# Four transformer layers on eight cores: biases as one-hot matrix products, one division per half, another start, other zero products

### What does this kernel compute?

```python
mod = silu(time_emb) @ Wmod + bmod
sh1, sc1, sh2, sc2, sh3, sc3 = split(mod, 6)
h = ln(x, ln1_w, ln1_b) * (1 + sc1) + sh1
q, k, v = split(h @ Wqkv + bqkv, 3)
x = x + attn(q, k, v) @ Wos + bos
h = ln(x, ln2_w, ln2_b) * (1 + sc2) + sh2
x = x + attn(h @ Wq + bq, context @ Wk + bk, context @ Wv + bv) @ Woc + boc
h = ln(x, ln3_w, ln3_b) * (1 + sc3) + sh3
x = x + gelu(h @ W1 + b1) @ W2 + b2       # layer 1: (h @ W1a + b1a) * gelu(h @ W1b + b1b)
```

### What does the change do?

Biases of q, k, v, the context projection and the feed-forward's first layer are added in PSUM by TensorE: the last 64 columns of `vec` are turned once into rows (`Ba00`, high part in rows 0 to 63, low part in rows 64 to 127), and a one-hot column of `select` picks a row in one more matmul ahead of each 128-column product. ScalarE and VectorE then work on whole banks, where they went in pieces of 128 columns with a bias each. The output bias is one product where it was two. In layers 2 and 3 the four groups of weighed heads of a half share one bank, and are divided by one reciprocal and one multiplication. At the start, `cond` arrives as one row of 1 KB and is spread over the partitions by a matmul with ones; the first modulation sums are four multiplications with accumulation; the identity and the vectors are issued by ScalarE; the first chunk's low part is made half by GpSimd and half by VectorE; the memset of `keys_c` comes first. The `slot_free` semaphores go, and SyncE waits for the readers' own. Before the first projection TensorE has 4, 10 and 14 products of zeros where it had 8; in the order there are 81 of them where there were 119. All four order texts are new.

```diff
-IDLE_FIRST = 8
-FIRST_CHUNKS = 5
+IDLE_EARLY, IDLE_FIRST, IDLE_LAST = 4, 10, 14
+CONST_CHUNKS = 5
...
+            def bias_of_rows(o, bias, j):
+
+                r = bias_row(bias) + j
+                nc.tensor.matmul(o, vec_rows[:], select[:, r:r + 1].to_broadcast([P, o.shape[1]]), start=True, stop=False)
...
                 for j in range(many):
+                    if bias:
+                        bias_of_rows(bank(name)[:, j * n:(j + 1) * n], bias, first + j)
                     for k in range(DT):
...
-                    for part in range(2):
-                        nc.tensor.matmul(out_view(st, tok), select[:, st.index:st.index + 1].to_broadcast([ROWS, P]),
-                                         bias16[:, part], start=part == 0,
-                                         stop=False)
+                    pe.wait_ge(select_made, 1)
+                    nc.tensor.matmul(out_view(st, tok), select[:, st.index:st.index + 1].to_broadcast([P, P]), bias16[:],
+                                     start=True, stop=False)
...
+            pe.wait_ge(zeros_set, 1)
+            keep_clock(OUT_BANK, IDLE_EARLY, 0)
+            pe.wait_ge(ones_set, 1)
+            pe.wait_ge(cond_in, 16)
+            nc.tensor.matmul(cond_all, ones_row[:], cond_row[:], start=True, stop=True).then_inc(cond_spread, 1)
+            keep_clock(OUT_BANK, IDLE_FIRST, 0)
             pe.wait_ge(ident_in, 16)
             for tok in range(TT):
                 turn_hidden(STAGES[0], tok)
-            pe.wait_ge(zeros_set, 1)
-            keep_clock(OUT_BANK, IDLE_FIRST, 0)
+            keep_clock(OUT_BANK, IDLE_LAST, 0)
...
                 func = ACT.Gelu_apprx_tanh if st.layer == 2 else ACT.Gelu
-                for j in range(4):
-                    cut = slice(j * P, (j + 1) * P)
-                    last = nc.scalar.activation(bank(name)[:, cut], bank(name)[:, cut], func,
-                                                bias=col(f"ff_b1_{st.layer}", 4 * i + j))
-                last.then_inc(act_made, 1)
+                nc.scalar.activation(bank(name)[:], bank(name)[:], func).then_inc(act_made, 1)
...
-                dve.wait_ge(product_made, made(name))
-                nc.vector.reciprocal(recips[:, n % 2], heads_view(st, j, tok)[:, :, st.dh]).then_inc(recip_made, 1)
+                w, n_heads = [j] if st.big else range(4), 4 if st.big else H
+                dve.wait_ge(product_made, max(made(name_of("W", st, i, tok)) for i in w))
+                o, r = heads_view(st, j, tok), recips[:, n % 2, 0:n_heads]
+                nc.vector.reciprocal(r, o[:, :, st.dh]).then_inc(recip_made, 1)
                 dve.wait_ge(recip_made, n)
...
+            def first_sums():
+
+                c = MOD_CHUNKS[0]
+                dve.wait_ge(cond_copied, 1)
+                dve.wait_ge(chunk_in[slot_of(c)], chunk_arrived(c))
+                for j in range(4):
+                    s = staged(c)[:, j * D:(j + 1) * D]
+                    nc.vector.scalar_tensor_tensor(s, s, 1.0, cond[:, 0], ALU.mult, ALU.mult,
+                                                   accum_out=first_mods[:, j:j + 1]).then_inc(mod_reduced_first, 1)
```

More of the change, by code:

```diff
@@ L206, in plan_products @@
 def plan_products():
-    products, places, rounds, count = {}, {}, [0] * BANKS, 0
+    products, places, shared, rounds, count = {}, {}, {}, [0] * BANKS, 0
     for name, found in [("Ha00", [0, 1]), ("Ha01", [2, 3])] + PE_ORDER:
@@ L218, in plan_products @@
             continue
+        if name[0] == "W" and not parsed(name)[1].big:
+            _, st, _, tok = parsed(name)
+            count += 1
+            for b in found:
+                rounds[b] += 1
+                shared[st.index, tok] = (b, rounds[b])
+            products[name, 0], places[name, 0] = count, shared[st.index, tok]
+            continue
         for k, b in enumerate(found):
@@ L226 @@
 PRODUCTS, PLACES = plan_products()
+TAKERS = {name for name, found in PE_ORDER if found}
 def positions(order, kinds, before=()):
@@ L401, in build @@
         chunk_in = [sem(f"chunk_in{i}") for i in range(SLOTS)]
-        slot_free = [sem(f"slot_free{i}") for i in range(SLOTS)]
         rows_in, rows_high, rows_split = sem("rows_in"), sem("rows_high"), sem("rows_split")
@@ L532, in heads_view @@
         def heads_view(st, j, tok):
-            return bank(name_of("W", st, j, tok))[:, 0:4 * (st.dh + 1)].rearrange("p (h e) -> p h e", h=4)
+            n = 4 if st.big else H
+            return bank(name_of("W", st, j, tok))[:, 0:n * (st.dh + 1)].rearrange("p (h e) -> p h e", h=n)
         def out_name(st, tok):
@@ L689, in turn_context, with turn_vectors, bias_of_columns, wait_biases @@
                 last.then_inc(product_made, 1)
-            def tiles(name, w, src, rows_k, many, n, cut):
+            def turn_vectors(name):
+                pe.wait_ge(vectors_doubled, 1)
                 wait_bank(name)
+                nc.tensor.transpose(bank(name)[:, 0:P], vec_twice[:], ident[:]).then_inc(product_made, 1)
+            def bias_of_rows(o, bias, j):
+                r = bias_row(bias) + j
+                nc.tensor.matmul(o, vec_rows[:], select[:, r:r + 1].to_broadcast([P, o.shape[1]]), start=True, stop=False)
+            def bias_of_columns(o, bias, j):
+                r = bias_row(bias) + j
+                nc.tensor.matmul(o, select[:, r:r + 1].to_broadcast([P, o.shape[0]]), vec_rows[:], start=True, stop=False)
+            def wait_biases():
+                wait_taken(pe, "Ba00")
+                pe.wait_ge(select_made, 1)
+            def tiles(name, w, src, rows_k, many, n, cut, bias=None, first=0):
+                wait_bank(name)
+                if bias:
+                    wait_biases()
                 for j in range(many):
+                    if bias:
+                        bias_of_rows(bank(name)[:, j * n:(j + 1) * n], bias, first + j)
                     for k in range(DT):
@@ L697, in tiles @@
                                        [w[p][0:rows_k, k, j * P:(j + 1) * P] for p in range(2)],
-                                       [src[p][0:rows_k, k, cut] for p in range(2)], k == 0, k == DT - 1)
+                                       [src[p][0:rows_k, k, cut] for p in range(2)], k == 0 and not bias, k == DT - 1)
                 last.then_inc(product_made, 1)
@@ L705, in project_hidden @@
                 wait_weights(st, of, i)
+                bias, first = bias_of(st, of) if of in "qk" else f"ff_b1_{st.layer}", 4 * i + (FT if of == "gate" else 0)
                 tiles(name, weights(st, of, i), [hidden[:, p] for p in range(2)], P, 4 if st.kind == "ff" or st.big else 2,
-                      P, tok_cut(tok))
+                      P, tok_cut(tok), bias, first)
             def project_context(name, of):
@@ L736, in project_values @@
                 wait_weights(st, "v", i)
-                w = weights(st, "v", i)
+                w, bias, rows_n = weights(st, "v", i), bias_of(st, "v"), cut.stop - cut.start
                 wait_bank(name)
-                for k in range(DT):
-                    last = product(bank(name)[0:cut.stop - cut.start, 0:(512 if st.big else D)],
-                                   [src[p][0:rows_k, k, cut] for p in range(2)],
-                                   [w[p][0:rows_k, k] for p in range(2)], k == 0, k == DT - 1)
+                if bias:
+                    wait_biases()
+                n = 512 if st.big else P if bias else D
+                for j in range(DT if bias else 1):
+                    o, at = bank(name)[0:rows_n, j * n:(j + 1) * n], slice(j * n, (j + 1) * n)
+                    if bias:
+                        bias_of_columns(o, bias, j)
+                    for k in range(DT):
+                        last = product(o, [src[p][0:rows_k, k, cut] for p in range(2)],
+                                       [w[p][0:rows_k, k, at] for p in range(2)], k == 0 and not bias, k == DT - 1)
                 last.then_inc(product_made, 1)
@@ L851, in weigh_values @@
                     ring = turned_index(st, u, tok) % TURNED
+                    to = o[:, x if st.big else h]
                     if st.kind == "cross":
-                        last = product(o[:, x], [turned[0:M, ring, p, at * P:(at + 1) * P] for p in range(2)],
+                        last = product(to, [turned[0:M, ring, p, at * P:(at + 1) * P] for p in range(2)],
                                        [values_c[st.big][0:M, p, h, 0:e] for p in range(2)], True, True)
@@ L857, in weigh_values @@
                         i = 2 * at + kt
-                        last = product(o[:, x], [turned[:, ring, p, i * P:(i + 1) * P] for p in range(2)],
+                        last = product(to, [turned[:, ring, p, i * P:(i + 1) * P] for p in range(2)],
                                        [values[st.big][:, p, kt, h, 0:e] for p in range(2)], kt == 0, kt == TT - 1)
@@ L864, in turn_heads @@
                 name = name_of("R", st, m, tok)
-                for j in [m] if st.big else range(4):
```

(138 more changed lines are left out.)

288 lines of the change are left out of this document (150 added, 138 removed).

### What does the profiler show before the change?

How to read it: one execution, slowest core, us unless ns; L and a number is a source line. 1 busy time by engine, 2 the same in 40 slices (tenths; PEclk the granted TensorE clock), 3 DMA queues, 4 the chain that set the end, 5 groups by cost and what they waited for, 6 DMA issues and landing times.

```text
span 371.0 us, 11276 instructions; the slowest of 8 cores (366.9 to 371.0 us)
## 1 busy us (share of the span) xinstructions
PE 339.0 (91%) x4221; PEld 255.0 (69%) x4221; DVE 313.7 (85%) x744; ACT 290.1 (78%) x729; POOL 174.1 (47%) x132
## 2 busy tenths in 40 slices
PE   0699888999999999899999999998999979998997
PEld 0376656767797897687888985556657745665675
DVE  4899999999998668999899688999886679987853
ACT  1566999868999999897796667988888769958864
POOL 2479987997687686930521320007327510050030
PEclk9999999999999999999999999999999989999999
DMA  5983767459254545341071102003311510000000
GB/s 149 319 253 124 226 181 212 126 176 310 80 152 139 171 121 167 113 121 54 3 242 23 52 2 59 3 2 94 86 53 58 178 52 3 2 3 2 3 0 30
DMA packets 11781, 38.41 MB, mean 104 GB/s; under 512 B 1303, under 2 KB 2768, under 8 KB 11728
## 3 DMA queue, kind: packets, MB, share of 16 engines
q1 hardware_dynamic: 11728, 37.69, 32.9%
HBM read 37.42 MB, written 0.26 MB: 102 GB/s over the span
## 4 chain that ended last, share of the span: by engine, by line
PE 52%; DVE 24%; ACT 9%; issue 6%; DMA 5%; POOL 3%; DVEq 0%; SPq 0%; ACTq 0%; POOLq 0%
PE bank L593 12%; PE bank L595 11%; PE bank L594 11%; PE bank L826 6%; DVE turned L1168 5%; ACT probs L1074 5%; DVE neg_max L1360 4%; PE bank L673 2%; PE bank L795 2%; PE bank L870 2%; DMA cond<-in_cond 2%; DMA staging<-in_w 2%; PE bank L883 1%; DMA staging<-in_mod_w 1%; PE bank L754 1%
## 5 line engine op out<-in xcount | busy, mean ns | idle before, releaser
L1074 ACT ACTIVATE probs<-bank,neg_max 128x256 f32<-128x256 f32 (+1 forms) x256 | 83.6, 422 | 9.8 <-DVE neg_max L1360 7.8
L1563 POOL TENSOR_TENSOR rstd<-var_eps,minus_half 128x1 f32<-128x1 f32 x24 | 13.2, 552 | 142.9 <-DVE var_eps L1180 142.5
L1168 DVE TENSOR_TENSOR turned<-bank,turned 128x512 f16<-128x512 f32 (+1 forms) x96 | 63.6, 681 | 2.6 <-ACT turned L1086 2.0
L826 PE MATMUL bank<-ident,probs 128*128 128x128 f32 (+1 forms) x384 | 57.3, 280 | 6.3 <-ACT probs L1074 2.8
L1086 ACT CAST turned<-bank 128x512 f16<-128x512 f32 (+1 forms) x96 | 55.7, 601 | 5.3 <-PE bank L826 3.7
L1360 DVE TENSOR_REDUCE neg_max<-bank 128x2 f32<-128x512 f32 (+1 forms) x96 | 56.5, 611 | 2.6 <-PE bank L795 2.1
L826 PEld LDWEIGHTS bank<-ident,probs 128*128 128x128 f32 (+1 forms) x384 | 41.4, 143 | 19.8 <-ACT probs L1074 10.1
L1541 POOL TENSOR_TENSOR self_w<-staging,self_w 128x1024 f16<-128x1024 f32 x18 | 38.9, 2162 | 19.0 <-ACT self_w L942 18.1
L1541 POOL TENSOR_TENSOR cross_w<-staging,cross_w 128x1024 f16<-128x1024 f32 (+1 forms) x21 | 43.8, 2085 | 4.8 <-ACT cross_w L942 3.1
L1541 POOL TENSOR_TENSOR ff_w<-staging,ff_w 128x1024 f16<-128x1024 f32 x18 | 38.4, 2132 | 3.9 <-ACT ff_w L942 3.2
L673 PE MATMUL bank<-zeros 128*128 128x512 f16 x127 | 37.3, 398 | 0.1
(11 more groups left out here) (207 smaller groups left out, 1100.5 us busy)
## 6 DMA issues: line engine op xcount, KB each, us to landing
staging<-in_w SPq DMA_DIRECT2D x58, 512.0 KB, 4.7
staging<-in_mod_w SPq DMA_DIRECT2D x11, 512.0 KB, 4.5
x<-in_x SPq DMA_DIRECT2D x1, 256.0 KB, 3.5
staging<-in_w SPq DMA_DIRECT2D x1, 256.0 KB, 4.3
out_dram<-x SPq DMA_DIRECT2D x2, 128.0 KB, 1.7
cond<-in_cond SPq DMA_DIRECT2D x1, 128.0 KB, 6.1
cos_t<-in_cos_t SPq DMA_DIRECT2D x1, 128.0 KB, 7.4
sin_t<-in_sin_t SPq DMA_DIRECT2D x1, 128.0 KB, 8.5
```

The source lines that it names most:

```text
L826: last = nc.tensor.transpose(bank(name)[0:n, i * P:(i + 1) * P], probs[:, ring, i * n:(i + 1) * n], ident[:])
L1074: last = nc.scalar.activation(probs[:, n % PROBS, r * w:(r + 1) * w], bank(name, k)[:, r * w:(r + 1) * w], ACT.Exp, bias=neg_max[:, m % 4, ...
L1168: return nc.vector.tensor_tensor(o, src, high, ALU.subtract)
```

### How fast was the old version?

| what | value |
| --- | --- |
| time, median of 3 runs | 374.01 us (373.66 to 374.67) |
| the profiled execution's own time, and its span | 372.86 us, 371.0 us |
| spans of the eight cores | 366.9 to 371.0 us |
| busy: TensorE, VectorE, ScalarE, GpSimd | 339.0, 313.7, 290.1, 174.1 us |
| chain that ended last | TensorE 52%, VectorE 24%, ScalarE 9%, issue 6%, DMA 5%, GpSimd 3% |
| matmuls of zeros (line 673) | 127, 37.3 us busy, 398 ns mean |
| read from HBM | 37.42 MB, 102 GB/s over the span |

### Faster or slower?

Run time stayed within half a per cent, down by 0.36%.

The changed kernel took 372.63 us (median of 17 runs) against 373.96 us for the kernel before (median of 17 runs beside them): ratio 0.9964, 95% interval 0.9947 to 0.9981. It is 0.4% faster, where 2.5% were forecast.

A forecast was written before the change was run, and what follows sets the result against it. The start was taken as bound by `cond` and VectorE, then weight chunk 0; in layer 3 no engine is full and they wait in turn. Sum: 374.0 - 3.5 (start) - 3 (feed-forwards) - 4 (VectorE) + 1 (TensorE) = 364.5 us, range 359 to 370.

The forecast's parts named there:

- the strongest way to a slower kernel: Layers 2 and 3: with 38 zero products fewer TensorE's clock drops in stretches, 10 us more, giving 376 us; slower 0.06.
- the addition to 128x2 at the kernel's start: Start, before the first projection: one addition takes 1.98 us, counted within VectorE's sums and gains up to 14.8 us.
- the shorter steps of VectorE: Attentions of layers 2 and 3: fewer reciprocals and multiplications, whole-bank low parts; a third of 12 us counted, 4 us gained.
- the feed-forwards: Four layers, layer 1's gates included: whole-bank gelus cut each group's latency by about 0.5 us or more; about 3 us gained.
- The term of the one-hot products against the missing zeros: TensorE: some 90 more short products, 4.5 us of streaming, more than paid for by 38 fewer zeros; 1 us cost counted.
- The start: Before the first projection: `cond` lands some 4 us earlier, projection at about 13.3 instead of 16.9 us; 3.5 us gained.

### Why was the forecast wrong?

The main cause: the change's new orders put VectorE's placing of keys (copies of the keys under a mask, which TensorE needs for its scores) beside GpSimd's long passes, and what that cost in waits and in TensorE's clock ate most of the gain. With one name moved back in GpSimd's order (the multiplication of modulation chunk m3.1, from 223 us to about 254), and all the rest of the change kept, the kernel took 0.985 of the time of the kernel before (interval 0.9807 to 0.9892), where the change as it stood took 0.9964. That is some 368.4 us, inside the forecast range of 359 to 370. The mean core went from 367.9 to 364.8 us, and to 362.9 when the keys of the next stage were placed early as well; in the kernel before it takes 370.0.

Point by point:

- The step that failed: the forecast's sum has no term for waits that the new orders make, and none for the clock. It named the lower clock only as the strongest way to a slower kernel (38 zero products fewer in the order, so the lower level in layers 2 and 3, 10 us more) and gave that a chance of 0.06. What the runs showed: the lower level came on all eight cores at 230 us, on half of them at 260 and on half at 305. By the line through 128 core spans the missing clock makes an estimated 4.2 us of a mean core (367.9 against 363.7 at full clock), of which the kernel before, at a mean clock of 0.996, would have some 1.0 as well; the slowest core, whose time counts, had a mean clock of 0.974 where all cores had 0.983. And the reason was another than forecast. Ten more zeros in the wait took the dip at 230 away, but so did the removal of TensorE's 1.9 us wait with the zeros still missing, and that gained more: stage g took 39.6 us against 41.1.
- The forecast read the addition to 128x2 at the kernel's start, 1.98 us, as VectorE's own cost. It was a wait: GpSimd's pass of 2.15 us began 0.20 us before it and ended 0.02 us before its end, and on the four cores where that pass begins later the same addition takes 0.16 us. The same meeting, later in the kernel, is what the forecast left out.
- In the attentions of layers 2 and 3 the forecast counted 4 us for the shorter steps of VectorE. That was too low, once the waits and dips are out of the way. Stage k fell from 22.3 to 19.1 us in the change itself, stage j from 38.3 to 36.9 in runs where most cores have no dip in it, stage g from 39.7 to 36.8 with m3.1 back and the keys placed early, and h gained nothing: some 7 us. In the change as it stood g lost 3.8 and k, j gained 4.0, so the four came to 0.
- For the feed-forwards the forecast counted 3 us of gain; they cost 2.0 (stages c, f, i and l). The gelus were priced right, twelve passes of 586 ns, and stages i and l gained 0.7 and 0.4. But stage f was full on TensorE before the change, 17.20 us of 17.20, so a shorter ScalarE could bring nothing there and its 32 one-hot products of biases (31 more products in all) had to cost their full streaming. Successive 128-column matmuls start about 0.055 us apart at the upper clock (19.72, 19.77 and 19.83 us on core 5 of the kernel before), which makes 1.7 us as an estimate; measured, with the wait for the modulation chunk out of the way, were 1.9 (19.2 against 17.3). The wait itself, which the forecast hadn't either, made the other 1.0: moving VectorE's sum three steps later took stage f from 20.2 to 19.2.
- The term of the one-hot products against the missing zeros (1 us of cost in all) is thus mis-sized: stage f alone paid 1.7 to 1.9 us, and it had no zeros in the kernel before that could pay for them. TensorE also got 123 more products other than zeros (4217 against 4094), not some 90. What the missing zeros gave back elsewhere, no run isolates.
- The start was to gain 3.5 us. It brought 1.4 at the first projection (14.8 us against 16.2, medians of the cores) and nothing at the end of stage a (81.1 against 80.6). The row of 1 KB did come early, and on core 3 the first gains were ready at 10.1 us and the projection began at 13.0, as forecast. On the other seven the gains came at 11.3 to 12.0, and on five of them the first weight chunk at 10.7 to 11.7 (median of the eight cores 10.9, in the kernel before 11.6). Stage a is about 2 us longer from its first projection on; why is open. With the start held back by 2.9 us the mean core took 0.9 us longer, or 1.4 at equal clock, so a third to a half of what is gained at the start stays to the end, as an estimate.
- Stage b gained 3.4 us that no step had named; no run isolates it.

The Trainium skill, page "SBUF — State Buffer", section "SBUF: two separate sides", says that VectorE, when its instruction runs in a two-port mode or has two inputs in the on-chip memory SBUF, and GpSimd share a pair of ports as an exclusive lock: the one that starts first holds it for a whole instruction, and the other blocks fully. The trace agrees: a pass of VectorE from SBUF to SBUF that takes 348 ns elsewhere took 2010 ns, from 223.78 to 225.79 us, and so ended 0.15 us after GpSimd's pass of 2.36 us that had begun before it, and it took at most 355 ns once that pass was elsewhere. A VectorE pass of 0.41 us that reads a PSUM bank kept its length beside the same GpSimd pass. In which mode the placing runs, no run shows.

### What carries over to other kernels?

When the order of a kernel's work is made anew, look in the trace for instructions whose longest time is several times their median: here two of twelve passes of the key placing, 4 us in sum, pointed to the cause. Keep VectorE's copies from SBUF to SBUF that TensorE waits for clear of GpSimd's long passes, and let those passes go where VectorE reads PSUM (0.41 us beside such a pass, as elsewhere). And price extra matmuls by the stage they fall in: in one where TensorE was full they cost all of their streaming (31 products, 1.7 to 1.9 us), whatever was taken out of another.

### What did the runs show of the hardware?

- In the changed kernel a wait of TensorE of 1.8 to 2.4 us ahead of stage g's scores was followed on all eight cores by the lower clock (granted 0.5), for 6.8 us (core 3) to 10.2 us (core 4). On core 3 TensorE was busy 3.08 us of the five that hold the wait. It isn't followed each time: in the runs with only a sum moved and with only the start held back the same wait (1.6 to 2.3 us) came before a dip on seven and on six of eight cores. Where the wait was at most 0.6 us, filled by zeros or made short, none of 28 cores fell there.
- A second wait of 1.7 to 1.8 us, near 258, was followed by a dip on four to eight of eight cores, by run, and was gone together with the dips when the keys were placed early.
- The fall comes after the wait, once TensorE is full again (on core 3 the wait ends at 227.8 and the clock falls at 229.7), so the profile shows it as a busy stretch with few matmuls: 23 on core 3 in 230 to 235, where the kernel before has 30 and the run with m3.1 moved back 48.
- Cores with the same program end up to 7 us apart in one execution (364.2 to 371.0), with a granted clock of 0.991 at 364.2 and 0.972 at 371.0. By a straight line through the 128 core spans (2.4 us for each 0.01 of clock) that difference in clock makes some 4.6 of the 6.8 us. A change that makes dips rarer on the mean core can still show little on the slowest of eight: with ten zeros more the mean core gained 1.2 us, and the time of the kernel not clearly anything.
